# Semantic graph layer: feature weights before the adjacency triangles, the diagonal and the bias off TensorE

## The diff under test

The layer is computed the other way round. The activations are first transposed on TensorE (h1T, 4 transposes a chain), split into high and low part out of PSUM, and multiplied with the three weight matrices side by side (z0 to z3, same shapes as before). Then sem multiplies the two strict triangles of the adjacency with all 4 graphs at once (2 matmuls of 512 columns instead of 12 of 128). The diagonal part is a scale by row, put on by a new DVE step (x1d); the bias is added to x1 by a new POOL step (x1b). The bias matmul and the preparation of its operands go (biasH, biasL, share_r); a reduction for the diagonal is new (dr). What is split into high and low is now the semantic weights (sWH, sWL) and not the adjacency (semH, semL). All the numbers of `PLAN` are new, so the order of the steps of all engines and stages differs.

```diff
@@ STEPS
     "front": {
-        "pe": ["outb", "inb", "hT", "in", "gates", "out", "z0", "z1", "z2", "z3", "sem"],
+        "pe": ["outb", "inb", "hT", "in", "gates", "out", "h1T", "z0", "z1", "z2", "z3", "sem"],
...
-        "dve": ["st0", "ag0", "ve0", "gz", "g", "e", "u", "x1", "st1", "ag1", "ve1", "h1L", "x2", "st2", "ag2", "ve2"],
-        "pool": ["rs0", "nb0", "rs1", "nb1", "rs2", "nb2"],
+        "dve": ["st0", "ag0", "ve0", "gz", "g", "e", "u", "x1", "st1", "ag1", "ve1", "h1L", "x1d", "x2", "st2", "ag2", "ve2"],
+        "pool": ["rs0", "nb0", "rs1", "nb1", "x1b", "rs2", "nb2"],
@@ PLAN, the semantic layer of chains 0 to 3
-            "z0": (22481, 28680, 34845, 47564), "z1": (23010, 29208, 35373, 48092),
-            "sem": (25782, 31947, 38145, 51967),
+            "h1T": (21988, 27065, 33002, 42764), "z0": (23718, 29562, 35499, 45070),
+            "z3": (26268, 32416, 37952, 47523), "sem": (27846, 33783, 39218, 49834),
...
-            "x2": (29256, 35047, 41245, 55067), "st2": (29981, 35772, 41969, 55792),
+            "x1d": (28098, 33946, 39352, 49218), "x2": (29886, 35803, 41202, 51872),
@@ POOL
+                if step == "x1b":
+                    pool.wait_ge(loaded["rows_bc"], 16)
+                    g.tensor_tensor(x1b[c][:, :, :], x1[c][:, :, :], over_b(rows_bc[:, 1, :]), ALU.add
+                                    ).then_inc(done, 1)
@@ DVE
+                if step == "dr":
+                    dve.wait_ge(*after_const("pool", "dg"))
+                    v.tensor_reduce(diag[:, :], diag_m[:, :], AX_X, ALU.add).then_inc(done, 1)
...
                 if step == "h1L":
                     dve.wait_ge(*after("front", "act", c, "h1H"))
-                    v.tensor_tensor(flat(hL[c]), flat(h[c]), flat(hH[c]), ALU.subtract).then_inc(done, 1)
+                    v.tensor_tensor(flat(hL[c]), bankB[c][:, :], flat(hH[c]), ALU.subtract).then_inc(done, 1)
+                if step == "x1d":
+                    dve.wait_ge(*after_const("dve", "dr"))
+                    dve.wait_ge(*after("front", "pool", c, "x1b"))
+                    dve.wait_ge(*after("front", "act", c, "z3"))
+                    v.scalar_tensor_tensor(out=flat(x1[c]), in0=ti[c], scalar=diag[:, 0:1], in1=flat(x1b[c]),
+                                           op0=ALU.mult, op1=ALU.add).then_inc(done, 1)
...
                 if step == "x2":
+                    dve.wait_ge(*after("front", "dve", c, "x1d"))
                     dve.wait_ge(*after("front", "pe", c, "sem"))
@@ ACT
                 if step == "h1H":
-                    act.wait_ge(*after("front", "act", c, step[:2]))
-                    a(flat(hH[c]), flat(h[c]), ACT.Copy).then_inc(done, 1)
+                    act.wait_ge(*after("front", "pe", c, "h1T"))
+                    a(flat(hH[c]), bankB[c][:, :], ACT.Copy).then_inc(done, 1)
@@ PE
+                if step == "h1T":
+                    pe.wait_ge(*after("front", "act", c, "h1"))
+                    transposes(bankB[c], h[c]).then_inc(done, 1)
                 if step in ("z0", "z1", "z2", "z3"):
...
-                    for m, (x_, w) in enumerate(((hH, a_semH), (hH, a_semL), (hL, a_semH))):
+                    if b == 1:
+                        pe.wait_ge(*after("front", "dve", c, "h1L"))
+                    for m, (x_, w) in enumerate(((hH, semWH), (hH, semWL), (hL, semWH))):
...
                 if step == "sem":
-                    pe.wait_ge(loaded["mats"], 16)
                     pe.wait_ge(*after("front", "act", c, "z3"))
-                    pe.wait_ge(*after_const("dve", "biasL", "colsum"))
-                    mm_(as_b(bankA[c]), share_r[:, :], over_b(bias_r[:, :]), start=True, stop=False,
-                        skip_group_check=True)
-                    for b in range(GB):
-                        for k in range(3):
-                            ins = mm_(bankA[c][:, b * P:(b + 1) * P], z[c][:, b, k, :], semW[:, k, :],
-                                      start=False, stop=k == 2, skip_group_check=True)
+                    pe.wait_ge(*after_const("pool", "sem0", "sem1"))
+                    for k in range(2):
+                        ins = mm_(bankA[c][:, :], a_sem[:, k, :], hw[c][:, k + 1, :, :].rearrange("p b d -> p (b d)"),
+                                  start=k == 0, stop=k == 1)
                     ins.then_inc(done, 1)
```

More of the change, by code:

```diff
@@ L73 @@
         "pe": ["warm1", "warm0", "colsum"],
-        "act": ["fh0", "semH", "Wg0H", "W2H", "W1H"],
+        "act": ["fh0", "sWH", "Wg0H", "W2H", "W1H"],
         "dve": ["half", "warm", "identr", "fst", "fag", "fve", "ebH", "in0", "ebL", "colsum", "rsL", "in1", "a_in",
-                "out0", "out1", "a_out", "biasH", "biasL", "W3H", "bgH", "bgL", "gb", "gbO", "gbIF", "W4H", "w1",
+                "out0", "out1", "a_out", "dr", "W3H", "bgH", "bgL", "gb", "gbO", "gbIF", "W4H", "w1",
                 "w2", "maskr", "w2r", "w2b", "w1r"],
-        "pool": ["ones", "zero", "ident", "frs", "fnb", "dg", "sem0", "sem1", "semL", "Wg0L", "W3L", "W1L", "W2L",
+        "pool": ["ones", "zero", "ident", "frs", "fnb", "dg", "sem0", "sem1", "sWL", "Wg0L", "W3L", "W1L", "W2L",
                  "W4L"],
@@ L107 @@
         "const": {
-            "warm1": (1350,), "warm0": (4259,), "colsum": (6400,),
+            "warm1": (1557,), "warm0": (5873,), "colsum": (8529,),
         },
         "front": {
-            "outb": (7296, 11363, 15418, 16793), "inb": (7764, 12687, 15885, 19861),
-            "hT": (9093, 13155, 16353, 20329), "in": (9619, 13595, 18117, 20769),
-            "gates": (10475, 14530, 18973, 24894), "out": (11831, 17261, 21625, 31091),
-            "z0": (22481, 28680, 34845, 47564), "z1": (23010, 29208, 35373, 48092),
-            "z2": (23838, 30035, 36201, 49508), "z3": (24366, 30563, 36729, 50036),
-            "sem": (25782, 31947, 38145, 51967),
+            "outb": (8753, 11956, 16017, 19097), "inb": (9217, 12420, 16481, 21315),
+            "hT": (9681, 13742, 16945, 22424), "in": (10175, 14178, 18239, 22860),
+            "gates": (11060, 15121, 19561, 24853), "out": (12884, 17381, 20457, 31558),
[3 rows of a table added]
         },
         "gcn": {
-            "q": (37257, 41043, 48620, 61495), "w0": (41931, 42866, 54865, 63787), "w1": (43826, 44760, 57204, 65784),
-            "w2": (45741, 46676, 59496, 68790),
+            "q": (36537, 41868, 48938, 58646), "w0": (40940, 44142, 52446, 61630), "w1": (43246, 46108, 54766, 63962),
+            "w2": (51550, 48042, 57054, 66274),
         },
         "lstm": {
[5 rows of a table removed]
[5 rows of a table added]
         },
         "pair": {
-            "3.0xig": (84147, 94634), "3.0xfo": (85072, 96683), "3.1xig": (86392, 97146), "3.1xfo": (87318, 98071),
-            "3.1rig": (88243, 99066), "3.1rfo": (89366, 100190), "3.2xig": (90687, 102712), "3.2xfo": (91810, 103637),
-            "3.2rig": (93511, 104562), "3.2rfo": (95559, 105686),
+            "3.0xig": (83094, 90521), "3.0xfo": (84876, 91439), "3.1xig": (85335, 95080), "3.1xfo": (86336, 95998),
+            "3.1rig": (87254, 96916), "3.1rfo": (88386, 98048), "3.2xig": (89603, 99265), "3.2xfo": (91898, 100891),
+            "3.2rig": (92816, 102403), "3.2rfo": (93948, 103535),
         },
         "last": {
[5 rows of a table removed]
[5 rows of a table added]
         },
         "att": {
[5 rows of a table removed]
[5 rows of a table added]
         },
@@ L150 @@
         "const": {
-            "fh0": (7300,), "semH": (15953,), "Wg0H": (33235,), "W2H": (40604,), "W1H": (41137,),
+            "fh0": (801,), "sWH": (16604,), "Wg0H": (17004,), "W2H": (21839,), "W1H": (49009,),
         },
         "front": {
[6 rows of a table removed]
[6 rows of a table added]
         },
         "gcn": {
-            "qH": (38347, 42133, 53255, 62585), "y0": (43068, 44028, 56003, 64924),
-            "hin": (52758, 48759, 60872, 70398),
+            "qH": (37633, 43084, 50034, 60290), "y0": (42594, 45272, 53576, 63005),
+            "hin": (52646, 49530, 58150, 67370),
         },
         "lstm": {
[7 rows of a table removed]
[7 rows of a table added]
         },
         "pair": {
[4 rows of a table removed]
[4 rows of a table added]
         },
         "last": {
[10 rows of a table removed]
[10 rows of a table added]
         },
         "att": {
[5 rows of a table removed]
[5 rows of a table added]
         },
@@ L201 @@
         "const": {
[L202 to L207, removed]
+            "half": (877,), "warm": (878,), "identr": (1614,), "fst": (3195,), "fag": (5681,), "fve": (5930,),
+            "ebH": (6346,), "in0": (6553,), "ebL": (6685,), "colsum": (8953,), "rsL": (9214,), "in1": (9415,),
+            "a_in": (9739,), "out0": (9942,), "out1": (10830,), "a_out": (11154,), "dr": (11357,), "W3H": (20685,),
+            "bgH": (21627,), "bgL": (40605,), "gb": (41806,), "gbO": (42008,), "gbIF": (43233,), "W4H": (43312,),
+            "w1": (65730,), "w2": (65933,), "maskr": (71542,), "w2r": (77547,), "w2b": (84633,), "w1r": (125072,),
```

(64 more changed lines are left out.)

## The program it belongs to

```python
h = jnp.maximum(_layernorm(x, axis=-1), 0.0)
x = x + _L0_gnn_ref(h, adj, adj, ...)
h = jnp.maximum(_layernorm(x, axis=-1), 0.0)
x = x + _L1_gnn_ref(h, L1_gnn_W, adj, L1_gnn_bias)        # the semantic layer
h = jnp.maximum(_layernorm(x, axis=-1), 0.0)
x = x + _L2_gnn_ref(h, adj, ...)                          # GCN, then LSTMs of 1 to 4 steps
h = jnp.maximum(_layernorm(x, axis=-1), 0.0)
x = x + _L3_gnn_ref(h, adj, L3_gnn_W, L3_gnn_a)           # attention

def _L1_gnn_ref(x, W, adj, bias):
    adj_0 = jnp.diag(jnp.diagonal(adj))
    adj_1 = jnp.triu(adj, k=1)
    adj_2 = jnp.tril(adj, k=-1)
    h = jnp.einsum('bjf,kfo->kbjo', x, W)
    out = jnp.einsum('ij,bjo->bio', adj_0, h[0]) + jnp.einsum('ij,bjo->bio', adj_1, h[1]) + jnp.einsum('ij,bjo->bio', adj_2, h[2])
    return out + bias[None, None, :]
```

## Where the time went without the edit

| what | value |
|---|---|
| time, median of 3 runs | 159.01 us |
| span of the profiled execution, slowest core | 157.0 us (cores: 156.1 to 157.0) |
| PE busy | 147.8 us, 94% |
| DVE busy | 124.1 us, 79% |
| ACT busy | 121.0 us, 77% |
| POOL busy | 30.2 us, 19% |
| chain that ended last | PE 61%, DVE 16%, ACT 14%, POOL 3%, issue 3% |
| granted TensorE clock | 1.00 until 140 us, 0.95 in 140 to 157 us |

### Its profile

How to read it: one execution, slowest core, us unless ns; L and a number is a source line. 1 busy time by engine, 2 the same in 40 slices (tenths; PEclk the granted TensorE clock), 3 DMA queues, 4 the chain that set the end, 5 groups by cost and what they waited for, 6 DMA issues and landing times.

```text
span 157.0 us, 2879 instructions; the slowest of 8 cores (156.1 to 157.0 us)
## 1 busy us (share of the span) xinstructions
PE 147.8 (94%) x929; PEld 123.0 (78%) x929; DVE 124.1 (79%) x431; ACT 121.0 (77%) x321; POOL 30.2 (19%) x54
## 2 busy tenths in 40 slices
PE   6979999999999999999999998999999978989991
PEld 2446767978989998789899976978999978767671
DVE  4587999999675179668788689697897889998793
ACT  3247899988869747969994883955779799999970
POOL 2633263051594035000000000000000031403000
PEclk9999999999999999999999999999999999999997
DMA  3779600000000000000000000000000000000125
GB/s 100 198 173 272 237 17 0 2 0 0 6 0 0 0 4 2 0 0 0 4 0 0 0 2 0 4 0 2 0 0 4 0 0 0 4 0 2 33 71 165
DMA packets 7183, 5.12 MB, mean 33 GB/s; under 512 B 768, under 2 KB 6144, under 8 KB 7168
## 3 DMA queue, kind: packets, MB, share of 16 engines
q1 hardware_dynamic: 7168, 4.94, 11.3%
HBM read 3.89 MB, written 1.05 MB: 31 GB/s over the span
## 4 chain that ended last, share of the span: by engine, by line
PE 61%; DVE 16%; ACT 14%; POOL 3%; issue 3%; DVEq 0%; POOLq 0%; ACTq 0%
PE bank L1103 15%; PE bank L1097 7%; ACT h L846 7%; PE bank L1089 7%; PE bank L1091 7%; PE bank L991 4%; PE bank L1056 3%; PE bank L1045 3%; PE bank L983 2%; DVE xin L833 2%; POOL rs L494 2%; PE bank L1214 2%; PE bank L1220 2%; PE bank L1083 2%; PE bank L1078 2%
## 5 line engine op out<-in xcount | busy, mean ns | idle before, releaser
L907 ACT ACTIVATE z<-bank,gb 128x128 f32<-128x128 f32 (+3 forms) x102 | 42.4, 464 | 10.0 <-PE bank L1103 8.3
L1103 PE MATMUL bank<-e,WhhT 128*128 128x128 f32 (+2 forms) x160 | 29.9, 332 | 0.6 <-DVE e L774 0.5
L1103 PEld LDWEIGHTS bank<-e,WhhT 128*128 128x128 f32 x160 | 23.1, 191 | 4.0 <-DVE e L774 1.1
L494 POOL TENSOR_TENSOR rs<-ve,half 128x4 f32<-128x4 f32 (+1 forms) x17 | 17.4, 1025 | 43.4 <-DVE ve L576 38.4
L1089 PE MATMUL bank<-hH,WihH 128*128 128x256 f32 (+2 forms) x72 | 22.1, 325 | 0.0
L846 ACT ACTIVATE h<-x,nb,rs 128x128 f32<-128x128 f32 x48 | 20.2, 488 | 1.3 <-POOL nb L498 1.2
L1091 PE MATMUL bank<-hH,WihL 128*128 128x256 f32 (+2 forms) x72 | 20.5, 300 | 0.0
L1097 PE MATMUL bank<-hL,WihH 128*128 128x256 f32 (+2 forms) x72 | 17.4, 305 | 0.1
L1089 PEld LDWEIGHTS bank<-hH,WihH 128*128 128x128 f32 x72 | 13.6, 189 | 0.8 <-issue 0.2
L1091 PEld LDWEIGHTS bank<-hH,WihL 128*128 128x128 f32 x72 | 13.6, 190 | 0.6
L1097 PEld LDWEIGHTS bank<-hL,WihH 128*128 128x128 f32 x72 | 11.6, 189 | 1.4 <-DVE hL L737 0.5
(11 more groups left out here) (143 smaller groups left out, 339.3 us busy)
## 6 DMA issues: line engine op xcount, KB each, us to landing
xin<-in_x SPq DMA_DIRECT2D x8, 128.0 KB, 4.8
WihT<-in_wih_t SPq DMA_DIRECT2D x1, 1024.0 KB, 11.9
out<-xin SPq DMA_DIRECT2D x8, 128.0 KB, 1.9
WhhT<-in_whh_t SPq DMA_DIRECT2D x1, 768.0 KB, 11.8
rows_bc<-in_rows SPq DMA_DIRECT2D x1, 320.0 KB, 7.4
mats<-in_sem_gcn_w SPq DMA_DIRECT2D x1, 320.0 KB, 9.1
graph_t<-in_graph SPq DMA_DIRECT2D x1, 256.0 KB, 4.4
attW<-in_att_w SPq DMA_DIRECT2D x1, 64.0 KB, 9.3
```

What stands on the lines that cost most here:

```text
L494: return g.tensor_tensor(rs[c][:, of], ve[c][:, 0, of], half[:, of], ALU.pow)
L907: return a(dst, src, ACT.Tanh, bias=gb[:, p - 1, which:which + 1], scale=(1.0 if which == G else 0.5) * (1.0 if p == 1 else 0.5))
L1103: ins = mm_(dst, weights[:, which * P:(which + 1) * P], x_, start=False, stop=True, skip_group_check=True)
```

## Forecast, written ahead of the run

DVE, PE and ACT were taken as nearly full in the front (24 to 32 us), then PE alone from about 38 to 57 us. 159.0 less 2.6 us of PE work, nothing given back, made 156.4 us, between 155.2 and 158.6.

## On the chip

Slower: a run takes 0.87% more time than it did.

The changed kernel takes 160.92 us (median of 20 runs), the kernel before 159.2 us beside it; the ratio is 1.0087, with a 95% interval of 1.0067 to 1.0107. It is slower by 0.9%; the forecast was 156.4 us.

The account below looks back on a forecast made before the run.

Parts of the forecast that it names:

- TensorE saves 2.6 us: On PE, bias matmul and 12 blocks go, four transposes and two products come: net 0.65 us a chain, 2.6 for four.
- ScalarE's work stays the same in size: On ACT, the amount of work was claimed unchanged; no time was added or taken off for it.
- VectorE's added pass, 0.69 us a chain: On DVE, one more pass over the tile a chain, 2.8 us for four, three in the full front stage.
- Weight and gate-bias preparation put off to after 40 us: On DVE, moving this preparation later pays for most added passes; chains 0 to 2 leave the front at about old times.
- GpSimd has room for the bias addition (1.84 of 8 us busy): On POOL, busy 1.84 of 8 us, the added bias addition was claimed to fit.
- Nothing given back in the front: In the front stage, none of the 2.6 us of PE work saved was to be lost again.
- The strongest way to the other side: Three DVE passes and three transposes wholly on the front's path, 3.5 us, against 2.6 back: 159.9 us; slower had chance 0.11.

## Looking back

### Why the prediction was wrong

The change makes the kernel slower by 0.87% (ratio 1.0087, medians 160.92 and 159.2 us), where 156.4 us had been forecast. The main cause, shown by run: the new GpSimd steps of the semantic stage, the bias addition and the low part of the weights, were placed beside VectorE steps that read SBUF alone (two with two SBUF inputs, one a cast), in the stretch where VectorE is full, and each held the other up. On the core that kept its clock, VectorE's cast of the third LSTM weights took 0.85 instead of 0.43 us, the residual of chain 1 1.49 instead of 0.69 us, and the mixing of chain 3 2.41 instead of 1.12 us, 2.5 us in all. With GpSimd's order alone altered and all work kept, the ratio to the kernel before went from 1.0087 to 0.9956, 1.3% or 2.1 us. A second cause is of nearly the same size: a load that came too late and a granted clock that fell, each on some cores, made some cores slower than others, and the slowest sets the time.

Point by point:

- TensorE saves 2.6 us: right. Transposes 0.46 us a chain, the two products 1.72 us, against 2.83 us before.
- ScalarE's work stays the same in size: right in size, but its first new step, the cast of the semantic weights, now needs a load some 10 us earlier than the matmuls before had. The forecast put nothing for that wait. The load took 7.6 to 13.2 us from core to core, ScalarE stood up to 2.2 us for it, and everything behind it in its order stood too; the core with the longest wait ended at 159.1 us beside one at 156.3 us. With GpSimd's order mended, issuing that load one place earlier took the ratio from 0.9956 to 0.9872, another 1.3 us.
- VectorE's added pass, 0.69 us a chain: right in size (0.73 us), and a real cost where VectorE is full. Without it, the diagonal left out, the best core gained 1.1 us and the kernel about 0.6% (1.0087 to 1.0025), half of what three such passes are.
- Weight and gate-bias preparation put off to after 40 us, "where DVE has room": the room was used up. On the core that kept its clock VectorE was busy 7.52 of 8 us at 40 to 48 us (5.25 before), and TensorE, which that stretch was to be bound by, 7.32 of 8 and then 9.22 of 10 us, where it had been full before.
- "GpSimd has room for the bias addition (1.84 of 8 us busy)": this is the step that failed. The busy share says that GpSimd is free, not that VectorE can run beside it. The bias addition takes 1.27 us, the low part of the weights 1.18 us, and the VectorE steps beside them took 0.42 to 1.29 us longer.
- "Nothing given back in the front": it fell with that step. ScalarE stood 1.03 us for the gate step behind VectorE's stretched ones, with the activations for TensorE next in its order. TensorE, now fed late, was busy 6.68 of 8 us at 24 to 32 us, and after the thin stretch at 24 to 26 us its granted clock fell from 2.4 to 1.2 GHz on three of the eight cores, for about 6 us on two of them; core 6 ended at 158.9 us this way, without any wait for a load. The strongest way to the other side that was named, VectorE's passes and the hand-over wholly on the path with 159.9 us, had the sign and nearly the size of the outcome, but not its mechanism: the time fell by 2.1 us with all the passes kept.

The remainder closes within what was tried: filling matmuls and the earlier load together, with GpSimd's order left as changed, gave 0.9973, so the fallen clock and the late load are worth 1.8 us (1.0087 to 0.9973), and GpSimd's order at most the 1.6 us from there to 0.9872, since that step also takes the filling matmuls out again (0.3 us by the median of the cores without a wait). Taken first, the order is worth 2.1 us; with it no core's clock fell in the front of the profiled execution, so the two causes overlap. With order and load both mended the kernel takes 157.13 us, 2.0 us less than before. The 0.6 us that this lacks to the forecast saving of 2.6 us was not traced by a run. Two things in the trace of that kernel fit, and are only argued: VectorE steps are still stretched by 1.6 us, and on one core TensorE was busy 6.97 of 8 us at 40 to 48 us and 9.43 of 10 us at 48 to 58 us, where the kernel before had it full, with a wait of 0.8 us for VectorE, busy 7.80 of 8 us there. Filling alone did not help (1.0073): in its profiled execution one core with a late load ended at 159.3 us, beside seven at 156.1 to 156.9 us.

The Trainium skill, SBUF — State Buffer, "Who interferes with whom", says that GpSimd and VectorE share a port pair as an exclusive lock, that a VectorE step with two SBUF inputs contends with a GpSimd step that reads SBUF, and one in a two-port mode with GpSimd altogether. The trace agrees for large GpSimd steps: 2.41 against 1.12 us beside the bias additions, and no stretching (1.13 us) beside a GpSimd step where one of VectorE's inputs was in PSUM. It does not for a small one: in the kernel before, a GpSimd step on 128x4 elements took 1.10 us beside VectorE's mixing step with two SBUF inputs, and that took 1.13 us, as elsewhere.

### What to carry to other kernels

When work moves to an idle GpSimd, read the VectorE timeline at that very moment: put the GpSimd step beside VectorE steps with an input in PSUM or beside statistics (0.85 us beside a bias addition, 0.87 us elsewhere), not beside two-input SBUF steps or casts, above all where VectorE is full. When an operand is used earlier than before, compare the landing of its load on the slowest core with the new first use, since an in-order engine passes that wait on to every step behind it. Look at all eight cores before and after: a change can leave the best core as it was and still lose through the worst.

### What the hardware showed that was not expected

- Even a tiny step is held. With GpSimd's order altered, VectorE's step on 128x12 elements (gg) took 0.69 us beside the bias addition, against 0.15 us otherwise.
- The hold works both ways: GpSimd's 128x128 subtraction took 0.91 us beside VectorE's two-input step, 0.45 us alone.
- TensorE's clock fell in the middle of the kernel without the engine ever standing still for long: busy 1.10 of 2 us ahead of it on core 6. Core 2 showed 1.11 of 2 us in the same execution and kept 2.4 GHz there.
- One and the same load, issued at the same place by all cores, took between 7.6 and 13.2 us to land within one execution.
